# One set of seven PSUM banks, given out by a table of lifetimes, in a fused attention and feed-forward kernel

### Which lines change?

All banks but `o_bank` become one list of seven. A function `_banks` goes through the 64 slots of an iteration in TensorE's order and gives each product or job the bank that comes free first by a table of assumed lifetimes (`HELD`, in slots; the second product of a pair counts 0.4 more). It goes round four times, so the table closes on itself, and the result `BANK` is used by every iteration. Every product and job now passes `take_bank`, which waits for whatever released the bank's last user: the reduction for a row product, the exponential for a transposed one, the known reader for a job. Nothing else of the order changes, and no instruction of work is added or removed.

```diff
-S_BANKS = [n % 3 for n in range(TILES - 1)] + [1]
-BANK = {job[1:]: n % 2 for n, job in enumerate(ORDER)}
+HELD = {"S": 1.0, "ST": 0.9, "OT": 1.5, "MT": 1.4, "X1T": 1.6, "QK": 1.4, "V": 1.4, "AT": 2.5, "OP": 1.5, "X2T": 2.5, "A": 2.5,
+        "B": 1.5, "DN": 1.5}
+POOL_OF = {}
+SHARED = (0, 1, 2, 3, 4, 5, 6)
+
+def _banks():
+    free = [0.0] * 7
+    for _ in range(4):
+        bank = {}
+        for t in range(8 * QUADS):
+            k, m = t // 8, t % 8
+            items = ([("S", 16 * ((k + 2) % QUADS) + 2 * m + j) for j in range(2)] + [("ST", 16 * k + 2 * m + j) for j in range(2)]
+                     + [job[1:] for job in JOBS.get(t, ())])
+            for name, n in items:
+                x = min(POOL_OF.get(name, SHARED), key=lambda x: free[x])
+                bank[name, n] = x
+                free[x] = t + HELD[name] + (0.4 * (n % 2) if name in ("S", "ST") else 0)
+        free = [f - 8 * QUADS for f in free]
+    return bank
+
+BANK = _banks()
...
-        st_bank = [pb(f"st{n}", [P, T], F32) for n in range(2)]
-        s_bank = [pb(f"s{n}", [P, T], F32) for n in range(3)]
+        banks = [pb(f"bank{n}", [P, T], F32) for n in range(7)]
         o_bank = pb("o_bank", [P, T], F32)
-        d_bank = [pb(f"d{n}", [P, T], F32) for n in range(2)]
...
-        def job_used(name, n, b):
+        def released(name, n, b):
+            if name == "S":
+                return s_used, TILES * b + n + 1
+            if name == "ST":
+                return exp_done, TILES * b + n + 1
...
             def take_bank(name, n, b):
...
+                x = bank_number(name, job_slot.get((name, n), n), b)
+                if x in last_on_bank:
+                    used, value = released(*last_on_bank[x])
+                    wait(pe, used, value)
+                last_on_bank[x] = (name, n, b)
+                return banks[x]
...
                 for j in range(2):
-                    wait(pe, exp_done, 128 * b + 16 * q + 2 * m + j - 1)
+                    bank = take_bank("ST", 16 * q + 2 * m + j, b)
...
                 for j in range(2):
-                    n = 16 * q + 2 * m + j
-                    back = next(d for d in range(1, 7) if S_BANKS[(n - d) % TILES] == S_BANKS[n])
-                    wait(pe, s_used, 128 * b + n - back + 1)
+                    bank = take_bank("S", 16 * q + 2 * m + j, b)
```

More of the change, by code:

```diff
@@ L339, in runs, with bank_number, job_bank @@
             return att if k < 7 else pre
[L341 to L347, removed]
+        def bank_number(name, n, b):
+            if b == B - 1 and name == "X2T":
+                return n
+            if b == B - 1 and name in ("A", "B"):
+                return 2 + (2 * n + "AB".index(name)) % 5
+            return BANK[name, n]
+        def job_bank(name, n, b):
+            return banks[bank_number(name, n, b)]
         x_v = x.rearrange("b (n p) e -> b p n e", p=P)
@@ L611, in _ @@
             for c in range(EC):
-                mm = pe.matmul(s_bank[0][:, :], ones[:, :], raw[:, c, :], start=(c == 0), stop=(c == EC - 1))
+                mm = pe.matmul(banks[2][:, :], ones[:, :], raw[:, c, :], start=(c == 0), stop=(c == EC - 1))
             mm.then_inc(qk_sum_ready, 1)
@@ L618, in _ @@
             pe.wait_ge(abs_done, 6)
-            pe.matmul(s_bank[1][:, 0:5], ones[:, :], abs_sums[:, 0:5], start=True, stop=True).then_inc(scale_ready, 1)
+            pe.matmul(banks[3][:, 0:5], ones[:, :], abs_sums[:, 0:5], start=True, stop=True).then_inc(scale_ready, 1)
             pe.wait_ge(vo_split, 2)
@@ L646, in exps @@
                     act.wait_ge(st_ready, 128 * b + 16 * q + n + 1)
-                    act.activation(probs[:, q % 2, chunk, 2 * pair + j, :], st_bank[j][:, :], ACT.Exp,
+                    act.activation(probs[:, q % 2, chunk, 2 * pair + j, :], banks[BANK["ST", 16 * q + n]][:, :], ACT.Exp,
                                    scale=exp_unit).then_inc(exp_done, 1)
@@ L651, in copy_x1T @@
                 act.wait_ge(pre_ready, NPRE * b + PRE_USED["X1T", c] + 1)
-                act.copy(xhT[:, 0, c, :], d_bank[BANK["X1T", c]][:, :]).then_inc(xh_high, 1)
+                act.copy(xhT[:, 0, c, :], banks[BANK["X1T", c]][:, :]).then_inc(xh_high, 1)
             def copy_raw(b, j):
@@ L657, in copy_raw @@
                     act.wait_ge(rope_step, rope_count(b, 0))
-                act.copy(raw[:, j, :], d_bank[BANK["QK", j]][:, :]).then_inc(pre_used, 1)
+                act.copy(raw[:, j, :], banks[BANK["QK", j]][:, :]).then_inc(pre_used, 1)
             def copy_v(b, h):
@@ L694, in copy_attnT @@
                 act.wait_ge(post_ready, NPOST * b + POST_USED["AT", c] + 1)
-                act.copy(attn_parts[:, 0, c, :], d_bank[BANK["AT", c]][:, :]).then_inc(attn_high, 1)
+                act.copy(attn_parts[:, 0, c, :], banks[BANK["AT", c]][:, :]).then_inc(attn_high, 1)
             def x2_high(b, c):
@@ L859, in finish @@
                 dve.wait_ge(down_ready, NT * b + n + 1)
-                dve.scalar_tensor_tensor(out=x2[:, n, :], in0=d_bank[BANK["DN", n]][:, 0:E], scalar=out_scale[:, 0:1],
+                dve.scalar_tensor_tensor(out=x2[:, n, :], in0=banks[BANK["DN", n]][:, 0:E], scalar=out_scale[:, 0:1],
                                          in1=x2[:, n, :], op0=ALU.mult, op1=ALU.add).then_inc(down_used, 1)
```

38 lines of the change are left out of this document (12 added, 26 removed).

### What did one profiled run look like?

How to read it: one execution, slowest core, us unless ns; L and a number is a source line. 1 busy time by engine, 2 the same in 40 slices (tenths; PEclk the granted TensorE clock), 3 DMA queues, 4 the chain that set the end, 5 groups by cost and what they waited for, 6 DMA issues and landing times. The chain is left out here.

```text
span 1038.9 us, 18247 instructions
## 1 busy us (share of the span) xinstructions
PE 907.7 (87%) x6150; PEld 334.3 (32%) x6150; DVE 874.6 (84%) x1658; ACT 729.9 (70%) x1379; POOL 605.2 (58%) x1110
## 2 busy tenths in 40 slices
PE   4289988889998899989998899989999899989957
PEld 2112222233342333433342333433343333333334
DVE  4997788889988899889988999889987999899224
ACT  2116787778877788678877788678867888778703
POOL 1103854587556855586657854686657855355642
PEclk9656799999999999999999999999999999999978
DMA  5310121102020112002020112002020111000000
GB/s 185 119 44 2 40 75 42 32 32 73 22 62 23 62 52 73 21 32 72 22 83 22 43 52 73 22 32 73 22 82 32 37 48 52 22 3 2 21 21 21
DMA packets 41918, 47.93 MB, mean 46 GB/s; under 512 B 3894, under 2 KB 34402, under 8 KB 41826
## 3 DMA queue, kind: packets, MB, share of 16 engines
q1 hardware_dynamic: 41826, 46.76, 14.1%
HBM read 29.45 MB, written 17.30 MB: 45 GB/s over the span
## 5 line engine op out<-in xcount | busy, mean ns | idle before, releaser
L777 DVE TENSOR_REDUCE row_max<-s 128x1 f32<-128x512 f32 x1024 | 649.4, 682 | 59.3 <-PE s L507 56.2
L647 ACT ACTIVATE probs<-st 128x512 f32<-128x512 f32 x1024 | 556.3, 598 | 150.0 <-PE st L495 143.0
L507 PE MATMUL s<-k_stack,q_stack 32*128 32x512 f16 x1024 | 263.1, 400 | 46.0 <-DVE row_max L777 44.4
L495 PE MATMUL st<-q_stack,k_stack 32*128 32x512 f16 x1024 | 274.2, 394 | 6.7 <-ACT probs L647 0.4
L518 PE MATMUL o_bank<-probs,v_sb 128*17 128x512 f32 x2048 | 277.9, 616 | 0.7 <-ACT o_sb L670 0.7
L507 PEld LDWEIGHTS s<-k_stack,q_stack 32*128 32x128 f16 x1024 | 62.4, 91 | 321.3 <-DVE row_max L777 240.6
L1124 POOL TENSOR_TENSOR o_rms<-o_ms,minus_half 128x8 f32<-128x8 f32 x64 | 106.5, 1663 | 5.0
L1139 POOL TENSOR_TENSOR gT<-x1n,gT 114x512 f16<-114x512 f32 x48 | 55.6, 1158 | 74.4 <-ACT gT L710 74.4
L1105 POOL TENSOR_SCALAR o_mul<-o_scaled,neg_lam 128x128 f32<-128x128 f32 x64 | 39.1, 611 | 99.9 <-DVE o_scaled L803 99.8
L576 PE MATMUL d<-x2T,t 128*114 128x512 f16 x336 | 89.5, 389 | 6.3 <-DVE x2T L840 6.3
L495 PEld LDWEIGHTS st<-q_stack,k_stack 32*128 32x128 f16 x1024 | 70.4, 91 | 69.9 <-ACT probs L647 61.2
(11 more groups left out here) (133 smaller groups left out, 1037.6 us busy)
## 6 DMA issues: line engine op xcount, KB each, us to landing
q_stack<-stack_q SPq DMA_DIRECT2D x64, 128.0 KB, 2.2
k_stack<-stack_k SPq DMA_DIRECT2D x64, 128.0 KB, 2.3
x_pre<-in_x SPq DMA_DIRECT2D x8, 512.0 KB, 4.0
stack_q<-parts SPq DMA_DIRECT2D x8, 512.0 KB, 2.7
stack_k<-parts SPq DMA_DIRECT2D x8, 512.0 KB, 3.2
q_stack<-max_rows SPq DMA_DIRECT2D x256, 2.0 KB
x_res<-in_x SPq DMA_DIRECT2D x8, 512.0 KB, 3.9
out<-x SPq DMA_DIRECT2D x8, 512.0 KB, 2.9
```

Source lines behind the costliest of these rows:

```text
L495: pe.matmul(st_bank[j][:, :], k_stack[rows, q, chunk * P:chunk * P + P], q_stack[rows, q, :], start=True, stop=True).then_inc(st_ready, 1)
L507: pe.matmul(s_bank[S_BANKS[n]][:, :], q_stack[rows, q, tile * P:tile * P + P], k_stack[rows, q, :], start=True, stop=True).then_inc(s_read ...
L647: act.activation(probs[:, q % 2, chunk, 2 * pair + j, :], st_bank[j][:, :], ACT.Exp, scale=exp_unit).then_inc(exp_done, 1)
L777: dve.tensor_reduce(row_max[:, q % 2, m // 2, max_slot(m, j):max_slot(m, j) + 1], s_bank[S_BANKS[16 * q + 2 * m + j]][:, :], AX.X, ALU.max ...
```

### What were the times without the change?

| | |
|---|---|
| median of 3 runs | 1040.19 us (1038.65 to 1042.39) |
| the profiled execution: its own time | 1040.77 us |
| its span, first to last instruction | 1038.9 us |
| mean granted TensorE clock | 0.943 of full speed |
| TensorE matmul busy | 907.7 us (87%) |
| VectorE busy | 874.6 us (84%) |
| ScalarE busy | 729.9 us (70%) |
| GpSimd busy | 605.2 us (58%) |

### What did the forecast say?

VectorE was taken to lead, with 10.9 us of slack in an iteration. Gains of 1.5 + 5.1 + 1.0 + 1.2 + 1.5 = 10.3 us off the profiled 1040.77 us gave 1030 us, range 1018 to 1042.

### Faster or slower?

New time over old: 0.986, so faster.

The changed kernel takes 1025.10 us (median of four runs, 1022.57 to 1032.3), the kernel before 1039.72 us beside it (1038.65 to 1042.39). The ratio is 0.986, with a 95% interval of 0.984 to 0.988: 14.6 us faster, where 10.3 had been worked out. The two sources number their lines differently, mostly 16 apart in the engines' functions: the reduction's L777 is L793 now, the matmul of `scores` L523 (L507 before), V L559 (L543); that of `transposed_scores` is 18 apart, L513 (L495).

A forecast was written before the change was run, and what follows sets the result against it.

The forecast's parts named there:

- E2 to E1: Second transposed product waits for the previous slot's first exponential (E1), not its second (E2), in 58 of 64 slots.
- jobs on young banks: Seven jobs wait for the previous slot's second reduction: taken as 0, ends +4.8 and -1 us an iteration.
- the waits that I had named as the sign of an error: Waits of jobs (L524, L551, L576) on the second reduction, appearing ahead of VectorE's waits, would show the prediction wrong.
- D1 later in the order: Previous slot's first reduction (D1) asked for two or three instructions later: 0, bounds -0.1 and +0.1 us a slot.
- Iteration 0, slots 29 to 63: From 128 to 182 us, VectorE's 7.7 us of waits fall to 2.6, a gain of 5.1 us.
- The low-clock stretch of iteration 0: From 109.8 to 124.9 us, clock 0.55: two or three split pairs of transposed products close, 1.0 us.
- Iterations 1 to 6: V in slot 62 starts earlier, 0.25 us of VectorE's 1.04 us wait in each of six iterations: 1.5 us.
- the waits of slots 12 to 16: About 0.4 us goes in each of two QK jobs, 0.8 us, but GpSimd's chain covers it: value 0.
- rival D: Slower: a new low-clock stretch in slots 32 to 63 costs 3.7 to 5.6 us in six iterations: 1056; chance 0.09.
- rival A: GpSimd's cover of slots 10 to 31 doesn't hold: 1.4 us more in six iterations, 1022 us; chance 0.15.
- Iteration 7 and the end: Waits of slots 13, 15 and 17 close, 1.2 us; ScalarE's waits from slot 48 on, 1.5 us; tail 0.
- rival B: The bubbles are lack of banks: all 9.8 us of six iterations go, 973 us; chance 0.04.

The follow-up runs named there:

- the wait put back: Changed kernel plus a wait before each transposed product for the second exponential of the slot before; 1.0056 against the kernel before, 1046.82 us.
- its control: Changed kernel plus a wait before each transposed product for an exponential two earlier, done in nearly every case; 0.9858 against the kernel before, 1026.77 us.
- the two split tables: Changed kernel with transposed products on two banks of their own, 0.996, or row products on three of their own, 0.9875, both against the kernel before.
- the moves: In the changed kernel, GpSimd's last two rotation steps moved behind the layer norm, 0.9849; ScalarE's two casts moved to slot 19, 0.9966; against the kernel before.
- rotation-only one: Changed kernel with GpSimd's last two rotation steps moved from slot 24 to behind the layer norm of slot 28; 0.9849 against the kernel before.
- both moves: Changed kernel with GpSimd's last two rotation steps behind the layer norm and ScalarE's two casts in slot 19; 0.9899 against the kernel before.

### Why was the prediction right, and where not?

The time (1030 forecast, 1025 measured) and the sign came out, by the mechanism named. Its terms fitted less well: three were too small, and the one for iterations 1 to 6 was forecast as a gain and measured as a small loss. That loss and a slower start (2.3 us together) offset part of what the others gave beyond the forecast (7.8 us), so that the total lies as near as it does is in part luck.

- *E2 to E1 carries it:* right, shown by the wait put back (+20 us), its control (0) and the two split tables (13 us with it, 4 without).
- *No cost of jobs on young banks:* in an undisturbed iteration of the changed kernel none of the waits that I had named as the sign of an error stands ahead of VectorE's. That they cost something once TensorE is late would fit the 6 us of the kernel with E2 put back, but was not tested.
- *D1 later in the order, 0:* about right for this table, which asks for D1 in 50 slots. The kernel in which it is asked for in few slots, and jobs wait less as well, won 0.6 us an iteration.
- *Iteration 0, slots 29 to 63:* forecast 5.1 us, with 2.6 us of waits left, 1.4 of them for V. In the same slots 3.8 us are left: V's 1.4 as worked out, 2.3 in slots 29 and 30 (0.3 kept for them), where the clock is low, and 0.1 in slot 33. The 0.9 us that I kept for slots 34 and 42 didn't come. From slot 32 to the end of the iteration the kernel gained 5.8 us.
- *The low-clock stretch of iteration 0:* 1.0 us forecast, and iteration 0 gained 3.9 up to slot 32. Of these, 2.6 were there by slot 20, ahead of the stretch: slots 0 to 20 were a term left out, put at nothing without a word. In them the low clock of the set-up ends earlier in the changed kernel, and VectorE's wait in slot 10 is 0.76 us for 2.25. The same 6 us, before and after:

```profile
87.90:93.90 6.00, 5.05 (x22) 1.75 (x26) 2.30 (x6) 2.36 (x5) 0.00 (x0) 0.50 0.00 0
87.90:93.90 6.00, 4.83 (x38) 1.84 (x37) 3.92 (x7) 4.15 (x9) 0.00 (x0) 1.00 0.00 0
```

That the banks did this is not shown: in the control with the passed wait, which has the same banks, the clock rises at 93.3 us, as late as before (93.9), and iteration 0 takes 102.6 us. Slots 20 to 32 gave 1.2 us, near the 1.0 forecast, but not by two or three splits: the stretch there is half as long (6.8 us for 13.7; from 109.8 to 124.9 us the clock is now 0.79, before 0.55), while VectorE stands up to 2.8 us in slot 27, behind a stop of TensorE of 2.6 us for an exponential that stands behind a cast.

- *Iterations 1 to 6:* this step failed. I had written +0.25 us each. Undisturbed iterations gained 0.4: V in slot 62 gave the 0.24 as worked out; the waits of slots 12 to 16 closed and were swallowed as worked out, but for the 0.3 us by which GpSimd's chain starts earlier; slots 32 to 60 lost 0.1 on balance, with 0.9 lost in the split of slot 48 and 0.3 won in that of slot 57 (below). The 0.3 us was not in the sum. But iterations 1, 4 and 6 lost 0.3, 0.6 and 0.7 us by a second low-clock stretch each. That is rival D in small: its mechanism, its place (two of the three near slots 50 and 58, the third in slots 31 and 32), but 0.7 to 1.1 us each against an undisturbed iteration in place of 3.7 to 5.6, and in three iterations, not six. Ahead of the one at 579 us TensorE had stood 1.73 us for GpSimd's layer norm; the lengthened wait that I had costed at nothing is what the engine did before its clock fell. The same wait of 1.7 us in iterations 2, 3 and 5 had no low clock behind it, so why it fell there stays open. I had named the clock as what would prove me wrong, and gave it a price only as a whole.
- *The cover by GpSimd, rival A:* it is a rival that didn't come true. The cover holds: slot 32 moved by 0.28 us, just as GpSimd's chain did, and like iterations with and without the cover agree. That the time is then free for the taking, which I expected of the moves, was wrong: the kernels in which the cover is open have more low-clock stretches.
- *Iteration 7 and the end:* mis-sized, 2.7 us forecast, 6.9 measured. VectorE's wait for row products between its start and slot 47 fell from 3.0 us in 7 places to 0.5 in 2. I had counted three of those places (slots 13, 15, 17); slots 1, 19 and 31 closed too (0.34, 0.47 and 0.45 us). From slot 44 to 62, 2.7 us came for the 1.5 forecast, and the tail after it, which I had put at 0, gave 0.9.
- *The rule of the Trainium skill* (Perfetto Trace Analysis, Optimization Strategy), that consistent bubbles can mean too little PSUM, by which rival B had 973 us: the steady bubbles stayed (5.7 us an iteration became 4.4), those of iteration 0 closed from slot 31 on, but for V's. The traces agree with it in iterations 0 and 7 alone, and there in part.

### What carries over to other kernels?

Ask of a buffer change not how many buffers there are but which event each instruction now waits for, and in which slots; a table of lifetimes is worth what it takes out of the one wait that is late. Then follow the time that it frees to the next engine: if that makes the leading engine's supplier stand longer somewhere, look at its clock right behind. An engine that leads can hold waits inside its busy time; look for an operation whose duration differs between places.

### What did the runs show of the hardware?

**TensorE's clock falls in new places.** In the kernel before there is one stretch of 3 to 4 us at the lower level in each steady iteration, in slots 19 to 21. In the changed kernel there are one or two, one of them of 6.8 us, in the rotation-only one two or three. Two of the stops ahead of them: 1.73 us (579 us, changed kernel) and 2.1 us (569 us, both moves). But stops of 1.7 us in the same slot of three other iterations were followed by none, the 2.1 us stop by 3.4 us in one iteration and by 10.2 in another, and others came with no stop above 1 us, such as those of slot 50. So the length of a stop alone doesn't foretell them, and I can't say from these runs what does. What a stretch costs differs: 6.8 us of it in slots 20 to 23 in place of 3.4 cost nothing by slot 32 (changed kernel, iteration 6), where GpSimd sets the pace; 10.2 us in place of 3.4 around slot 26 cost 2.8 us (both moves, iteration 3); 3.4 us in slots 50 and 58 cost 1.1 to 1.3 us each (both moves, iteration 4). Executions of the changed kernel range from 1022.57 to 1032.3 us, with a mean clock of 0.946 and 0.931.

**A small operation of VectorE stands while GpSimd works.** L799 writes 128 x 16 elements. It takes 0.18 us, but 1.17 when it starts 0.02 us after a GpSimd operation of 1.16 us, and the two end 0.03 us apart. In the kernel before it took 0.30 in the same slot, since GpSimd began that operation 0.2 us after it; the other one, in slot 57, took 1.07. So 0.25 us of relative shift decided 0.9 us an iteration. All 36 instructions of L799 and L804 in the changed kernel that take over 0.23 us (the others take 0.16 to 0.23) end 0.03 to 0.04 us after a GpSimd instruction that was running when they began. Not every GpSimd instruction holds them: beside its L1140 (128 x 8, 1.66 us), with over 1 us of it still to run, each took 0.17 to 0.18 us. In the profile this stands as busy time of VectorE. The Trainium skill (GPSIMD Engine Reference, Specifications) says that GpSimd's SBUF interfaces are shared with VectorE, with contention for instructions in a two-port mode or with two SBUF inputs. The trace agrees for two inputs: L804 has them (0.81 us, and 0.17 once apart). L799 has one, and no run here shows whether it ran in a two-port mode.
